# Which queue stores the first chunk's weights, and which work of the next chunk goes first

**Profiler page.** The page is one execution under the profiler, slowest core; times in us unless marked ns, Lnnn a source line. Parts: engine busy times, 40 slices in busy tenths (PEclk is TensorE's granted clock), DMA queues, the critical chain, the costliest instruction groups (busy, mean ns, idle before and its releaser), DMA issues.

```text
span 3247.8 us, 36716 instructions; the slowest of 8 cores (3221.6 to 3247.8 us)
## 1 busy us (share of the span) xinstructions
PE 3029.4 (93%) x13930; PEld 1353.5 (42%) x13930; DVE 575.6 (18%) x879; ACT 802.5 (25%) x1243; POOL 37.6 (1%) x50
## 2 busy tenths in 40 slices
PE   1849978899999999999999999999999999999998
PEld 0314433343444444444444444444444444444444
DVE  0201121111221112211221112211122112211111
ACT  1311212312223222232223222232222322221121
POOL 0000000000000000000000000000000000000000
PEclk9869999999999999999999999999999999999999
DMA  8659999989975444553545435354354535453442
GB/s 157 129 113 177 182 190 198 248 208 216 219 214 193 144 154 162 184 181 115 185 159 198 147 110 189 137 194 145 133 162 172 168 114 186 157 172 130 145 166 104
DMA packets 131849, 540.48 MB, mean 166 GB/s; under 512 B 65391, under 2 KB 66648, under 8 KB 112480
## 3 DMA queue, kind: packets, MB, share of 16 engines
q10 hardware_dynamic: 19872, 354.55, 31.9%
q0 software_dynamic: 40480, 110.13, 18.6%
q1 hardware_dynamic: 71328, 73.45, 8.7%
HBM read 537.04 MB, written 71.30 MB: 187 GB/s over the span
## 4 chain that ended last, share of the span: by engine, by line
PE 83%; DMA 10%; SPq 4%; DVE 1%; issue 1%; ACT 1%; ACTq 0%; DVEq 0%; POOLq 0%
PE psH L619 14%; PE psB L619 14%; PE psA L619 14%; PE psCD L687 10%; PE psCD L692 9%; PE psEF L687 9%; PE psEF L692 9%; DMA w1buf<-scr 3%; DMA w1buf<-aW 3%; SPq L294 3%; PE psG L308 1%; DMA w1buf<-fW 1%; DMA w2buf<-fW 1%; SPq L351 1%; DMA scr<-w1buf 1%
## 5 line engine op out<-in xcount | busy, mean ns | idle before, releaser
L687 PE MATMUL psCD<-w2buf,H_sb 128*128 128x512 bf16 x1664 | 633.2, 381 | 7.4 <-DMA w2buf<-fW 4.0
L692 PE MATMUL psCD<-w2buf,H_sb 128*128 128x512 bf16 x1664 | 633.0, 380 | 0.0
L687 PE MATMUL psEF<-w2buf,H_sb 128*128 128x512 bf16 x1664 | 630.8, 379 | 0.0
L692 PE MATMUL psEF<-w2buf,H_sb 128*128 128x512 bf16 x1664 | 630.7, 379 | 0.0
L619 PE MATMUL psH<-xnT,w1buf 128*128 128x512 bf16 x2168 | 525.6, 386 | 55.3 <-DMA w1buf<-aW 26.4
L619 PE MATMUL psA<-xnT,w1buf 128*128 128x512 bf16 x2176 | 519.0, 381 | 12.4 <-ACT H_sb L626 6.9
L619 PE MATMUL psB<-xnT,w1buf 128*128 128x512 bf16 x2168 | 516.5, 381 | 13.8 <-DMA w1buf<-scr 5.0
L619 PEld LDWEIGHTS psH<-xnT,w1buf 128*128 128x128 bf16 x2168 | 213.2, 99 | 320.6 <-issue 76.8
L697 DVE SCALAR_TENSOR_TENSOR oac<-psCD,prS,oac 128x1024 f32<-128x1024 f32 x96 | 123.3, 1284 | 1172.4 <-PE psCD L692 1119.9
L619 PEld LDWEIGHTS psA<-xnT,w1buf 128*128 128x128 bf16 x2176 | 212.8, 98 | 273.6 <-issue 24.6
L619 PEld LDWEIGHTS psB<-xnT,w1buf 128*128 128x128 bf16 x2168 | 211.3, 98 | 272.2 <-issue 23.1
(11 more groups left out here) (112 smaller groups left out, 868.1 us busy)
## 6 DMA issues: line engine op xcount, KB each, us to landing
w1buf<-scr ACTq DMA_DIRECT2D x36, 3072.0 KB, 13.1
w2buf<-scr ACTq DMA_DIRECT2D x36, 3072.0 KB, 21.5
w1buf<-scr ACTq DMA_DIRECT2D x28, 2048.0 KB, 9.9
w2buf<-scr ACTq DMA_DIRECT2D x24, 2048.0 KB, 15.4
w2buf<-aW POOLq DMA_DIRECT2D x12, 3072.0 KB, 41.5
w1buf<-aW POOLq DMA_DIRECT2D x6, 3072.0 KB, 23.7
scr<-w1buf POOLq DMA_DIRECT2D x6, 3072.0 KB, 25.9
scr<-w2buf SPq DMA_DIRECT2D x6, 3072.0 KB, 19.1
```

Source lines behind the costliest of these rows:

```text
L687: pop(lambda t, k=fk, s0v=stv, s1v=spv, ii=i: t.matmul(bC, H_sb[:, k * CT + ii * 128:k * CT + (ii + 1) * 128], w2buf[:, w2o + k * D:w2o + ...
L692: pop(lambda t, k=fk, s0v=stv, s1v=spv, ii=i: t.matmul(bD, H_sb[:, k * CT + ii * 128:k * CT + (ii + 1) * 128], w2buf[:, w2o + k * D + 512: ...
```

**Starting point.**

| what | value |
|---|---|
| two timed runs | 3245.36 and 3722.61 us (median 3483.98) |
| profiled execution | 3249.32 us; span 3247.8 us, the cores 3221.6 to 3247.8 |
| TensorE matmuls busy | 3029.4 us, 93% of the span |
| TensorE busy from 90 to 213 us | 63.86 of 123 us, granted clock 0.74 |
| from 213 to 360 us | 137.80 of 147 us, clock 0.97 |
| from 360 to 590 us | 193.28 of 230 us, clock 0.93; the DMA engines 0.97 busy |
| from 1000 us to the end | 2222.01 of 2247 us, clock 1.00 |
| eight matmuls of 512 columns at full clock | 1.73 us |
| issue to landing, chunk 0, an expert (median) | w1buf 23.7, w2buf 41.6, store of w1buf 25.9 us |
| the same for a quarter of the dense layer | 18.1, 29.8, 17.5 us |

**Task.**

```python
xn = layernorm(x)                                    # 32768 tokens, d = 1024
h = gelu(layernorm(xn @ r1_w + r1_b) * ln_g + ln_b)  # router, H = 512
p = softmax((h @ r2_w + r2_b) / temp + route_bias)   # 6 experts
probs = p where p is among its top 2, else 0
hh = einsum('nd,edf->enf', xn, W1) + b1              # 6 experts, f = 1536
act = where(even expert, gelu(hh), silu(hh))
attn = einsum('ne,end->nd', probs, einsum('enf,efd->end', act, W2) + b2)
ffn = relu(xn @ fW1 + fb1) @ fW2 + fb2               # 1024 -> 4096 -> 1024
y = x + attn + ffn
```

**Modification.** The store of `w1buf` leaves GpSimd's queue. ScalarE issues it, after the first activation of the panel, on its own queue. The awaited events are the same: the load of `w1buf` before the store, and the store before the next load. And at the head of panel 1 of chunk 0 the router work of chunk 0 (affine and gelu, transposes of `hgT`) is put ahead of the normalization of chunk 1 and the transposes of its `xnT`. Two semaphores are declared and not used.

```diff
-                if c == 0:
-                    env.wait('gp', ('gw1', c, pi))
-                    wid = PX.index((kind, idx))
-                    ins = G.dma_start(scr1[wid, :, 0:KD * fw], w1buf[:, 0:KD * fw]) if E('gp') else None
-                    env.mark('s1', ('st1', pi + 1), ins, 16)
+
+            def emit_st1s(pw):
+                kindw, idxw = PX0[pw]
+                fwv = 1536 if kindw == 'e' else 1024
+                env.wait('s', ('gw1', 0, pw))
+                wid = PX.index((kindw, idxw))
+                ins = S.dma_start(scr1[wid, :, 0:KD * fwv], w1buf[:, 0:KD * fwv]) if E('s') else None
+                env.mark('s1', ('st1', pw + 1), ins, 16)
...
                         upbank[id(bk)] = ('s_ue', c, pi, f)
+                    if c == 0 and f == 0:
+                        emit_st1s(pi)
...
-        d_pre1[1] = chain(pre1[1], runlist(vp0[6]), pre0[7])
+        d_pre1[1] = chain(runlist(vp0[6]), pre0[7], pre1[1])
```

More of the change, by code:

```diff
@@ L44, in __init__ @@
         self.counts = {k: 0 for k in
-                       ('pe', 'v', 's', 'w1', 'w1g', 'w1h', 'w2', 'w3', 'w2g', 'w3g', 'gs', 'lx', 'dx', 'do', 's1', 's2',
+                       ('pe', 'v', 's', 'w1', 'w1g', 'w1h', 'w2', 'w3', 'w2g', 'w3g', 'w2y', 'w3y', 'gs', 'lx', 'dx', 'do', 's1', 's2',
                         'dt0', 'dt1', 'dt2', 'dt3', 'dh0', 'dh1', 'dh2', 'dh3')}
```

**Predicted.** TensorE was taken to bound the kernel from chunk 1 on, idling about 100 of 500 us in chunk 0. Gains of 35 and 25 us make 60, less 5 for contention: 3190 us from 3245, range 3168 to 3228.

**Effect.** Change in run time: -0.84%.

The changed kernel takes 3224.41 us (median), the kernel before 3253.56 us. The ratio is 0.9916, with a 95% interval of 0.9897 to 0.9936: about 27 us less (0.0084 of 3253.56), where 55 were forecast. The medians hold some disturbed runs, which the ratio leaves out. In the profiled executions the slowest core went from a span of 3247.8 to 3222.6 us, and the middle of the eight from 3239.4 to 3202.0 us; the slowest one after (core 5) had a mean granted clock of 0.975, the middle of the cores 0.983. From 120 to 240 us the granted clock was 0.73 there and on core 4, and 0.84 to 0.88 on the other six, so its turns in that stretch are longer than those of the middle core, by which the experiments are read.

The account below looks back on a forecast made before the run.

Parts of the forecast that it names:

- SyncE's queue held TensorE at the third panel: Head of chunk 0's third panel: TensorE stands still 38.5 us for hgT, behind 32 transposes of chunk 1's xnT.
- this gives 35 us: Third panel of chunk 0: with hgT first, the up product starts near 182 us instead of 217, gaining 35 us.
- the store's move gives 25 us: Chunk 0: store beside the w2buf load saves 4 us per expert, 2 to 3 per quarter, 4 at chunk 1's turn.
- 4 us off each expert's turn: Expert panels of chunk 0: a turn takes 47 us instead of 51.4, for each of four experts.
- a few us: Expert turns of chunk 0: TensorE will wait a few us for w2buf instead, so 47 us are expected, not 44.
- The strongest way to the other side: Store slows loads by 10 us in each of 10 panels: 100 us lost, 3310 us; slower by over 2%: chance 0.04.

**Why the prediction was wrong.**

The forecast was 3190 us, 55 us less than before; the kernel took 3224 us, 27 less by the ratio of 0.9916. The change acts in chunk 0, the first 512 tokens, which goes through ten panels: two quarters of the dense layer, three experts, two quarters, three experts. Each has an up product that reads w1buf and a down product that reads w2buf; a turn goes from the issue of a panel's load of w1buf to that of the next panel. "The middle core" is the median of the eight cores in a profiled execution. The main cause of the measured outcome is the reordering, which lets TensorE start the third panel of chunk 0 earlier, while the store's move only exchanged waits: alone it took 0.9906 of the time before (0.9874 to 0.9939), against 0.9916 (0.9897 to 0.9936) for both parts and 0.9981 (0.9928 to 1.0033) for the store's move alone.

- **That SyncE's queue held TensorE at the third panel, and that putting hgT first frees it: right.** The queue had issued 32 transposes of xnT (the next chunk's normalized tokens) ahead of the 16 of hgT (the router's activations of this chunk), which TensorE needs first. The wait for hgT there was 38.5 us before and 3.5 after.
- **That this gives 35 us: nearly right, in part by luck.** With the reordering alone the fourth panel's load of w1buf was issued 32.8 us earlier on the middle core (236.5 to 203.7), 29.9 of them in the third panel's turn (89.0 to 59.1). The forecast had the third panel's up product start near 182 us instead of 217; it started at 183.80 on the slowest core of the profiled execution. Two terms were wrong and cancelled: the eight transposes of the one tile of xnT that was needed were all issued by 159 us, not by 173, but the last of them took 20.46 us to land, so that TensorE waited 17 us for it. And 8.3 us lie ahead of the reordered work: the load of the second panel's weight was issued at 107.70 us on the slowest core before and at 99.41 us on the slowest one after, which goes with the store's move (on the middle core 104.6 us before and with the reordering alone, 98.9 with the store's move alone).
- **That the store's move gives 25 us: this is the step that failed.** From the fourth panel's load of w1buf to chunk 1's first the kernel took 326.6 us before and 327.2 after, and to chunk 2's first 722.5 and 720.6. The step said that the bytes stay and that the DMA engines are 0.97 busy, and still took 4 us off each expert's turn; engines that busy (0.95 before and 0.96 after over that stretch, middle core) left little room for it. The store, now beside the load of w2buf, makes it land after 52.7 us instead of 41.6. In that stretch TensorE waited 28.3 us for w1buf before; now it waits 10.5 us for w1buf and 23.4 for w2buf (middle core), and 17.7 us more for w2buf at the end of chunk 0, behind the stretch (slowest core), which is made up again within chunk 1. The late down product pushes back the next up product: the fifth panel's turn fell from 50.7 to 45.2 us, the sixth's rose from 34.8 to 46.8. The step also gave the fourth panel its 4 us, where TensorE had not waited for a weight at all: its turn stayed at 51.5 us. With the store cut to 512 bytes per partition and the queues, their order and the awaited events of chunk 0 unchanged, this stretch took 303.9 us, so that in its new place the store costs by its bytes. With the store issued only after the panel's last activation, w2buf landed after 41.4 us, but the kernel was slower, 1.0026 of before (0.9993 to 1.0058).
- **That TensorE would wait "a few us" for w2buf: the mechanism right, the size wrong.** It was set at what left 4 us of gain per expert. The rows had more: before the change the store and the rest of the load of w2buf together needed 27.1 us from the landing of w1buf (489.10 to 516.18), and the up product only 12 times 1.73 us, 20.7. Beside each other the two transfers need about as long: on the slowest core w1buf landed at 289.5 us and w2buf at 319.3, 29.8 us later, and TensorE waited 7.1 us.
- **The strongest way to the other side, 100 us lost to slower loads: it did not come about.** The load of an expert's w2buf did slow down, by 11 us, but that of w1buf did not (24.1 us, 23.7 before), and the store that had been waited for was then done, so one wait took the other's place.
- **The range of 3168 to 3228 us held the time,** but only at its upper edge, and the forecast itself asked for twice the gain.

That the move only exchanged one wait for another fits the Trainium skill, "DMA: Bandwidth & Descriptors", section "Queues, rings and completion order": each DMA engine takes turns between the queues that have work for it, packet by packet, so that a store on another queue shares the engines and adds none. The traces agree: the load of w2buf took 52.7 us beside the store and 42.0 us when the store's bytes were gone.

**What to carry to other kernels.**

Before a transfer is moved to another queue, read the DMA share of that stretch: here it was 0.95, and the move only chose which transfer landed late, while fewer bytes gave time. A queue that issues many small transfers in program order is a resource of its own, as SyncE's was with 48 transposes in 83 us: put first what TensorE's next product needs, count the tiles that are needed, not the block, and add the time that the last of them takes to land (20.46 us here). Judge such a change over the whole stage and past its end, since one turn was 5.5 us shorter here, the next 12 us longer, and the longest new wait lay at the end.

**What the runs showed that was not expected.**

- The store on ScalarE's queue got through at the cost of the casting load on GpSimd's queue: 16.1 us beside that load and 10.5 us where it came later, while the load of w2buf went from 42 to 52.7 us.
- Moving the store shortened a stretch that it was not meant for: with the store moved alone, the 16 transposes of hgT were issued in 24.66 us instead of 32.35, and the third panel's turn fell from 89.0 to 82.0 us.
- The fourth panel's turn stayed at 51.5 or 51.6 us (middle core) before, with both parts, with either part alone, and with hardly any bytes in the store. TensorE sets it: from one load to the next it ran the third panel's down product, router work and the fourth panel's up product, and waited for no weight. On the slowest core before, its waits there (239.4 to 291 us) were 3.5 and 2.1 us, both for VectorE.
